# Attention with a routed expert layer: side work re-timed against the attention steps, and filler matmuls at their start

**Profile.** How to read it: one execution, slowest core, us unless ns; L and a number is a source line. 1 busy time by engine, 2 the same in 40 slices (tenths; PEclk the granted TensorE clock), 3 DMA queues, 4 the chain that set the end, 5 groups by cost and what they waited for, 6 DMA issues and landing times.

```text
span 535.2 us, 8940 instructions
## 1 busy us (share of the span) xinstructions
PE 485.3 (91%) x3410; PEld 253.1 (47%) x3410; DVE 315.8 (59%) x702; ACT 447.1 (84%) x554; POOL 56.4 (11%) x56
## 2 busy tenths in 40 slices
PE   1966879889999998999999999999999999999995
PEld 1864222223312232221222222278888888888884
DVE  6797593775644565433232114179887768776675
ACT  1468879689898988999999999997787798878873
POOL 5110000210000006000000500196000000000000
PEclk9998899899999999999999999999999999999999
DMA  7502001000000200000000300011112111111210
GB/s 204 164 21 64 3 19 20 7 8 10 12 12 8 62 12 1 13 5 8 2 9 1 70 1 12 0 31 39 59 41 66 52 41 62 59 39 41 78 40 20
DMA packets 17740, 18.98 MB, mean 35 GB/s; under 512 B 2256, under 2 KB 11392, under 8 KB 17568
## 3 DMA queue, kind: packets, MB, share of 16 engines
q1 hardware_dynamic: 17696, 18.39, 12.5%
HBM read 15.17 MB, written 1.11 MB: 30 GB/s over the span
## 4 chain that ended last, share of the span: by engine, by line
PE 50%; ACT 20%; issue 8%; DVE 5%; SPq 1%; DMA 0%; ACTq 0%; DVEq 0%
ACT probs L508 20%; PE ring L1109 16%; PE pv L1126 16%; PE pv L1088 9%; PE ring L1071 5%; PE misc L915 2%; DVE probs L889 2%; SPq L358 1%; PE misc L1026 1%; PE misc L1005 1%; PE misc L1015 1%; DVE sums L800 1%; DMA sums<-o_sb 0%; DVE stats L541 0%; PE ring L1126 0%
## 5 line engine op out<-in xcount | busy, mean ns | idle before, releaser
L508 ACT ACTIVATE probs<-ring 128x1024 f32<-128x1024 f32 (+10 forms) x316 | 270.3, 1016 | 24.5 <-PE ring L1071 23.7
L1088 PE MATMUL pv<-probs,v_op 128*32 128x512 f32 (+11 forms) x1376 | 160.4, 539 | 8.1 <-DVE probs L889 7.7
L1071 PE MATMUL ring<-q_op,k_op 64*128 64x512 bf16 (+11 forms) x688 | 108.3, 353 | 14.7 <-ACT probs L508 7.1
L520 ACT ACTIVATE h_sb<-ring,b1T 128x512 f32<-128x512 f32 x128 | 80.8, 683 | 28.1 <-PE ring L1109 28.0
L889 DVE TENSOR_TENSOR probs<-probs,mask 128x400 f32<-128x400 f32 (+11 forms) x76 | 48.1, 657 | 85.1 <-ACT probs L508 84.8
L1071 PEld LDWEIGHTS ring<-q_op,k_op 64*128 64x128 bf16 x688 | 27.3, 94 | 145.6 <-ACT probs L508 122.1
L1109 PE MATMUL ring<-x_parts,w_parts 128*128 128x512 f32 x384 | 92.5, 390 | 0.0
L878 DVE TENSOR_TENSOR h_lo<-h_sb,h_hi 128x1024 fp32r<-128x1024 f32 x64 | 80.5, 1258 | 16.8 <-ACT h_hi L525 16.1
L1126 PE MATMUL pv<-h_hi,w_parts 128*128 128x512 f32 x248 | 82.6, 394 | 0.0
L1109 PEld LDWEIGHTS ring<-x_parts,w_parts 128*128 128x128 f32 x384 | 71.9, 188 | 15.9 <-issue 1.0
L525 ACT CAST h_hi<-h_sb 128x1024 fp32r<-128x1024 f32 x64 | 67.3, 1052 | 2.0
(11 more groups left out here) (129 smaller groups left out, 333.0 us busy)
## 6 DMA issues: line engine op xcount, KB each, us to landing
gb<-gates_dram SPq DMA_DIRECT2D x32, 256.0 KB, 3.1
raw<-in_L_ffn_w_dram SPq DMA_DIRECT2D x16, 256.0 KB, 3.1
sums<-o_sb SPq DMA_DIRECT2D x128, 16.0 KB
x_sb<-_attn_hidden_states_dram SPq DMA_DIRECT2D x4, 256.0 KB, 3.7
limrow<-limit_dram SPq DMA_DIRECT2D x1, 1024.0 KB, 8.9
out_dram<-x_sb SPq DMA_DIRECT2D x4, 256.0 KB, 2.4
wqkv<-in_L_attn_Wq_dram SPq DMA_DIRECT2D x1, 64.0 KB, 3.6
wqkv<-in_L_attn_Wk_dram SPq DMA_DIRECT2D x1, 64.0 KB, 3.4
```

The costliest lines, as they stand in the source:

```text
L508: nc.scalar.activation(to, of, ACT.Exp).then_inc(ring_drained, 1)
L520: ins = nc.scalar.activation(h_sb[:, m % 2, f, :], ring[:, s % 3, k, :], ACT.Gelu_apprx_tanh, bias=b1T[:, FT * (m % E) + f:FT * (m % E) + ...
L1071: ins = nc.tensor.matmul(to, k_op[rows, 2 * g + c, P * kt:P * kt + P], q_op[rows, u % 2, c, c0:QB], start=True, stop=True, tile_position=( ...
L1088: ins = nc.tensor.matmul(pv[32 * k:32 * k + 32, c0:QB], v_op[:, kt, col:col + 32], probs[:, n % 3, k, c0:QB], start=(kt == 0), stop=(kt == ...
```

**Starting point.**

- median of three runs: 537.58 us
- profiled execution, its own time: 536.99 us
- its span: 535.2 us
- TensorE busy: 485.3 us (91%)
- ScalarE busy: 447.1 us (84%)
- VectorE busy: 315.8 us (59%)
- exponentials, L508, 316 of them: 270.3 us, 24.5 us idle ahead of them, 23.7 of it for scores
- first exponential / first expert activation: at 53.09 us / at 348.56 us

**Task.**

```python
x = hidden_states                                   # (1, 2048, 128), float32
h = layernorm(x)
q, k, v = (h @ Wq + bq) * scale, h @ Wk, h @ Wv + bv      # 16 heads of 8
scores = q @ k.T                                    # key allowed if in the same or an earlier
                                                    # chunk of 100, or at most 50 ahead
x = x + (softmax(scores) @ v) @ Wo + bo
g = layernorm(x)
p = softmax(g @ gate_w.T)                           # 8 experts, the best 2 kept
x = x + sum over the two of p_e * (gelu(g @ w1_e.T + b1_e) @ w2_e.T + b2_e)
```

**Patch.** The four normalisation parts move from steps 4 to 7 of a block's next unit to steps 6 to 9. The projection and the four pieces of the second norm, of which three shared one step, get a step each (for the first block from step 5 of the unit on, for the others from step 3 on). Of the routing pieces three shared a step, and each has its own now; the split of the first block's expert input moves two steps forward. TensorE multiplies a constant into the accumulator, whose content isn't used, four times ahead of the first scores and three times after the scores of each of the first two steps.

```diff
-        _when = (*(_first[NG] + 4 + k for k in range(NORM_PARTS)),
-                 *(_first[NG + 1] + k for k in (3, 4, 4, 4, 5)), _first[NG + 2] + 3, _first[NG + 2] + 4,
-                 *(_first[NG + 3] + k for k in (2, 2, 2, 3, 5, 7)))
+        _when = (*(_first[NG] + k for k in (6, 7, 8, 9)),
+                 *(_first[NG + 1] + k for k in ((3, 4, 5, 6, 7) if _j else (5, 6, 7, 8, 9))),
+                 _first[NG + 2] + 3, _first[NG + 2] + 4, *(_first[NG + 3] + k for k in (2, 3, 4, 5, 6, 8)))
     else:
         _when = (N_STEPS + k for k in (2, 3, 4, 5, 6, 7, 8, 9, 11, 12, 13, 15, 16, 17, 19, 20, 21))
     for _n, _what in zip(_when, (*NORM_PARTS * ("normalise",), "project", "norm_2", "root_2", "root_2_end", "norm_2x", "x2_turn",
...
-    at_step(_first[NG + 3] + 3 if _j == 0 else FIRST_STEP[-1] + 4 if _j == 1 else N_STEPS + E * (_j - 1) + 6, "x_split", _j)
+    at_step(_first[NG + 3] + 1 if _j == 0 else FIRST_STEP[-1] + 4 if _j == 1 else N_STEPS + E * (_j - 1) + 6, "x_split", _j)
...
+            def keep_warm(count):
+
+                for _ in range(count):
+                    nc.tensor.matmul(pv[:], identb[:], k_op[:, 0, 0:QB], start=True, stop=True)
...
+                if n == 0:
+                    pe.wait_ge(wt_read, EARLY_W)
+                    keep_warm(4)
                 if n < N_STEPS:
                     scores(n)
+                if n < LAG:
+                    keep_warm(3)
```

**Estimate beforehand.** The prediction took ScalarE's exponentials to bound the kernel in the attention steps. Its terms summed as 537.6 - 3.0 + 0.7 - 0.9 = 534.4 us, 8 in 10 between 532.6 and 536.4 us.

**Outcome.** The kernel needs nearly the same time, 0.44% less.

The changed kernel took 535.2 us (median of five, 534.63 to 535.9) beside 537.58 us for the kernel before in the same session; the ratio is 0.9956 with a 95% interval of 0.9944 to 0.9967, so some 2.4 us less (1.8 to 3.0). Its profiled execution has a span of 532.8 us, beside 535.2 us.

What follows compares the result with a forecast made beforehand.

Steps and rivals of the forecast that it cites:

- Normalisation behind the transfer: First unit of the second query block: about 1 us of ScalarE's 4.0 us of waits stays, 3.0 us gained.
- Fillers free, and the clock kept up: First steps: filler matmuls run where TensorE waits for ScalarE, cost nothing and keep the clock up; some 0.9 us gained.
- Norm pieces between narrow masks: Second block's second unit: the 0.84 us late mask goes, but norm pieces stand between narrow masks; 0.7 us lost.
- The slower way, 539.5 us: Pieces between narrow masks cost a whole piece per step, 4 us over both units, 2 us gained; slower given 0.05.

**Why the prediction was right in direction and total, and where a step missed.**

The main cause of the 2.4 us is the first query block's normalisation two steps later. Before, in the second block's first unit, VectorE stood 6.17 us in front of a reciprocal for a transfer that had not landed, and the mask of a narrow step was queued behind it; TensorE waited 1.80 us for that mask and ScalarE three times, 4.0 us in all, for scores. With this move alone that stretch shrank from 17.32 to 14.49 us, and the kernel took 535.80 us beside 537.88 us. The fillers gain another 1.53 us; 1.78 us is lost behind the stretch, in the block's second unit and at the start of its third. The forecast was 534.4 us, between 532.6 and 536.4 us.

- **Normalisation behind the transfer: 3.0 us gained.** Right in mechanism and size for the stretch: 2.83 us, by the move of the first block alone. About 1 us of the old waits was to stay, since the parts still lie between the masks; one wait of 1.31 us stayed. In the later blocks the parts stand in wide steps, and their move changed nothing in sum, as forecast: from 121 us to the first expert activation the changed kernel takes 225.15 us, and the kernel before takes 225.19 us from the same step.
- **The same parts at the start of the next unit: no term of the sum.** With the normalisation move alone 0.46 us was given back there. The third and fourth part stand ahead of the masks of the first unit's last two steps, the fourth already in the next unit's first step; TensorE waited 0.78 and 0.34 us for these masks, where it hadn't waited before, came 0.45 us later to the projection (1.16 us), and ScalarE stood 0.58 us instead of 0.20 us for the scores behind it. This is read from the trace; no run moved the last two parts by themselves.
- **Fillers free, and the clock kept up: 0.9 us gained.** Right in mechanism, sized too low: with the fillers alone the first steps were 1.53 us shorter, and the first scores started 0.06 us behind the copy of the queries, as before. Before, TensorE had idled 1.53 us ahead of turning the first queries and 1.10 us behind it, while they were copied, and its granted clock then read 0.50 from 53 to 58 us, the lower of its two levels (1.2 GHz); with ten fillers it read 1.00, 2.4 GHz, there. The gain had been taken from the first values, the transposes and the next scores; the first scores (0.21 us) ran at the low clock too, and ScalarE's waits behind the other pieces shrank by 0.54 and 0.78 us, 1.32 us and not 0.9 us. The Trainium skill, "TensorE: Matmul & The Clock Gate", section "What's actually happening", says that a gate sets the array's clock by how busy it has been, with two states: the two granted levels agree.
- **Norm pieces between narrow masks: 0.7 us lost.** This step failed in size: 1.78 us was lost behind the stretch. With the pieces put back on their old steps 0.45 us was, the part told above, so the spread made 1.33 us of it. And 1.02 us of that is no matter of spreading: the second of the thirteen small operations that make the second norm's root came 0.11 us after GpSimd had begun its addition of the output bias and stood until it ended, 1.18 us in place of 0.17 us, and the next mask with it. With that addition two steps earlier the kernel took 533.9 us. I had priced the pieces by their durations alone and hadn't looked at what GpSimd does beside them. The spread by itself cost 0.31 us, and not where it was expected: the projection ahead of a short step cost ScalarE 0.17 us, no more than before, but with GpSimd's addition earlier the first steps of the third unit still took 0.65 us longer than before; the last norm piece stands in the first of them, ahead of a mask.
- **The slower way, 539.5 us:** a whole piece lost per narrow step, 4 us, with 2 us gained, which adds up to 539.6 us. It didn't come; what was lost in all was 1.78 us.

So the sum of the terms was -3.2 us and the measured one -2.4 us: 0.6 us more from the fillers, 0.2 us less from the normalisation, and 1.1 us more lost behind it, with 0.17 us from the start-up ahead of the first queries' copy, which is the same work in both kernels. That the total fell so near was in part luck: errors of opposite sign met.

**What to carry to other kernels.**

Where an engine serves its queue in order, hang work that waits on a transfer behind the work that others wait for: VectorE idled as long after the change as before (6.2 us), but no longer in front of a mask. When side work is moved to a new step, look at all engines there: a piece on VectorE may come to lie under a GpSimd instruction, as here for 1.0 us. The same holds for the last step of a unit and the first of the next: pieces there stood ahead of masks and cost 0.45 and 0.65 us in the steps behind. Fillers belong where TensorE waits for another engine anyway: ten of them, 2.7 us of matmuls in all, delayed nothing that the trace shows and brought 1.5 us.

**What the runs showed of the hardware.**

- A VectorE operation of 0.17 us (one tensor input, 128 x 4 float32 in SBUF) begun at 108.50 us, 0.11 us into a GpSimd addition of two SBUF tensors, lasted until 109.68 us, and the addition until 109.66 us. With the addition elsewhere it took 0.17 us. The Trainium skill, "SBUF — State Buffer", section "Who interferes with whom", says that VectorE in a two-port mode, which a tensor_scalar (one tensor input and constants, as here) can enter, contends with GpSimd for a shared port pair, and that whoever issues first has it for the whole instruction. This trace agrees as to who waited and how long; the mode itself no run here shows. The kernel before had such a meeting as well: a mask of 200 columns, begun at 99.45 us under an addition begun at 98.88 us, took 1.32 us beside 0.36 us in the changed kernel, but nothing waited for it. In the other order GpSimd was the slower: its second addition in the changed kernel, begun at 94.51 us under a mask of VectorE (from 94.41 us for 0.57 us), took 1.61 us beside 1.27 us (the profile's spans for GpSimd are rough).
- Not only the waiting itself cost time: at the old stall TensorE's granted clock was 1.00 from 94 to 96 us, where it worked for 0.61 us, and behind the wait of 1.80 us it averaged 0.59 and 0.56 from 96 to 100 us; the values of the next masked step ran for 1.68 us beside 0.94 us in the changed kernel. With the normalisation moved alone the clock read 1.00 throughout there.
